# Three opening loads move from SyncE's DMA queue to ScalarE's

**Profiler page.** One profiled execution on the slowest core, in us unless ns is written; L12 is line 12 of the kernel. 1 busy time (PEld: TensorE's weight loads), 2 busy tenths in 40 slices (PEclk: granted clock), 3 DMA queues, 4 the chain that ended last, 5 costly groups with the idle time before them and its releaser, 6 DMA issues.

```text
span 233.8 us, 4363 instructions; the slowest of 8 cores (232.1 to 233.8 us)
## 1 busy us (share of the span) xinstructions
PE 215.8 (92%) x1769; PEld 162.9 (70%) x1769; DVE 133.6 (57%) x295; ACT 116.8 (50%) x226; POOL 55.6 (24%) x59
## 2 busy tenths in 40 slices
PE   3999999899999999999997889999999999997992
PEld 2553666677768786796664546878888798854992
DVE  0478997676885004457499697484424426644334
ACT  2032567323375213656468696626755464553444
POOL 1666159900000000000000000034427060195000
PEclk9999999999999999999999999999999999999998
DMA  6999986999469500000000000840000000000001
GB/s 160 260 288 332 351 298 202 318 296 317 168 205 303 213 3 0 0 3 1 3 0 3 3 0 0 185 192 0 0 0 3 0 0 3 3 1 0 3 0 45
DMA packets 3764, 24.32 MB, mean 104 GB/s; under 512 B 576, under 2 KB 1056, under 8 KB 2464
## 3 DMA queue, kind: packets, MB, share of 16 engines
q1 hardware_dynamic: 3744, 24.04, 32.9%
HBM read 23.77 MB, written 0.26 MB: 103 GB/s over the span
## 4 chain that ended last, share of the span: by engine, by line
PE 72%; ACT 13%; DVE 9%; DMA 3%; issue 2%; SPq 0%; DVEq 0%
PE ps L811 7%; PE ps L530 6%; PE ps L616 6%; PE ps L578 5%; PE ps L940 4%; PE ps L464 4%; PE ps L1027 4%; PE ps L825 3%; PE ps L502 3%; PE ps L490 3%; DMA S<-in_x_k 3%; PE ps L989 2%; ACT S L1276 2%; PE ps L667 2%; PE ps L587 2%
## 5 line engine op out<-in xcount | busy, mean ns | idle before, releaser
L1069 ACT ACTIVATE S<-ps 128x512 f32<-128x512 f32 x36 | 21.1, 593 | 35.2 <-PE ps L464 13.3
L411 POOL TENSOR_TENSOR S_r<-S,S_r 128x1024 fp32r<-128x1024 f32 x4 | 9.6, 2401 | 119.6 <-ACT S_r L1354 119.6
L811 PE MATMUL ps<-HL_r,S_r 128*128 128x256 f32 x136 | 18.4, 284 | 0.8 <-ACT HL_r L1241 0.6
L811 PEld LDWEIGHTS ps<-HL_r,S_r 128*128 128x128 f32 x136 | 16.9, 189 | 1.9 <-issue 1.4
L530 PE MATMUL ps<-first,S 128*128 128x256 f32 x64 | 15.6, 387 | 0.3 <-ACT first L1073 0.3
L490 PE MATMUL ps<-S,VT 128*64 128x256 f32 x128 | 15.8, 387 | 0.0
L578 PEld LDWEIGHTS ps<-S 128*64 128x64 f32 x384 | 12.2, 137 | 3.9 <-issue 3.9
L940 PE MATMUL ps<-OT,S 128*128 128x256 f32 x64 | 14.5, 379 | 0.0
L616 PE MATMUL ps<-S,OT 128*128 128x256 f32 x64 | 14.4, 381 | 0.0
L1690 DVE SCALAR_TENSOR_TENSOR OT<-ps,late,OT 128x256 f32<-128x256 f32 (+1 forms) x14 | 6.8, 484 | 12.6 <-ACT OT L1250 12.6
L578 PE MATMUL ps<-S 128*64 128x64 f32 (+1 forms) x384 | 13.9, 225 | 0.1
(11 more groups left out here) (235 smaller groups left out, 468.2 us busy)
## 6 DMA issues: line engine op xcount, KB each, us to landing
S<-in_x_q SPq DMA_DIRECT2D x2, 2048.0 KB, 18.6
S<-in_x SPq DMA_DIRECT2D x1, 3072.0 KB, 13.5
S<-in_l_o SPq DMA_DIRECT2D x1, 3072.0 KB, 23.7
S<-in_x_o SPq DMA_DIRECT2D x2, 1024.0 KB, 16.8
S<-in_l_comp SPq DMA_DIRECT2D x1, 2048.0 KB, 14.3
S<-in_f SPq DMA_DIRECT2D x1, 2048.0 KB, 10.5
S<-in_x_v SPq DMA_DIRECT2D x1, 1024.0 KB, 13.8
S<-in_l_up SPq DMA_DIRECT2D x1, 1024.0 KB, 17.1
```

The lines of the kernel that those rows point to most:

```text
L411: g.tensor_tensor(x1q_lo[:, :, cut], x1q_w[:, :, cut], x1q_hi[:, :, cut].bitcast(F32), ALU.subtract).then_inc(q1_wlo, 1)
L811: last = mm(ps[:, 2 + 2 * s + j % 2, 0:CN], w[s][:, k, j * P:(j + 1) * P], x[:, k, :], start=n == 0 and k == 0, stop=n == len(gu) - 1 and ...
L1069: act_(dst, bank(b), ACT.Copy).then_inc(step_free[b], 1)
```

**Timings so far.**

| what | value |
|---|---|
| time, median of 3 runs | 236.0 us (235.89 to 236.74) |
| the profiled execution | 235.61 us |
| its span on the slowest core | 233.8 us (all cores 232.1 to 233.8) |
| TensorE busy | 215.8 us, 92% of the span |
| VectorE, ScalarE, GpSimd busy | 133.6, 116.8, 55.6 us |
| share of the chain that ended last | TensorE 72%, ScalarE 13%, VectorE 9%, DMA 3% |
| DMA, first three of 40 slices | busy 6, 9, 9 tenths; 160, 260, 288 GB/s |

**Task.**

```python
# self attention of layer 0 (x: 32 x 64 x 256, 16 heads of 16)
q = x @ Wq.T;  k = x @ Wk.T;  v = x @ Wv.T      # one key and value head for all
attn = softmax(rope(q) @ rope(k).T * scaling + causal) @ v
x = layernorm(x + attn @ Wo.T)
# cross attention of layer 0 (ctx: 32 x 64 x 128, 16 heads of 128)
k = rmsnorm(ctx @ Wk_x)                         # Wk_x: 128 x 2048, does not need x
v = ctx @ Wv_x
...
```

**Modification.** SyncE no longer issues `early` and the first two parts of `x0_k`. ScalarE issues them, on its own DMA queue, ahead of its table load. The loads' sizes, destinations and semaphores stay as they are. SyncE's queue goes from `first` straight to `a0_qrot`.

```diff
@@ SyncE
             load(first[:], a["first"], d_first)
-            load(early[:], a["early"], d_early)
-            for half in range(2):
-                load(xk_w[:, 512 * half:512 * half + 512], a["x0_k"][:, 512 * half:512 * half + 512], d_xk[half])
             load(view(S6, 0, 1536), a["a0_qrot"], d_a0)
             load(xk_w[:, 1024:2048], a["x0_k"][:, 1024:2048], d_xk[2])
             load(view(S1, 2048, 2048), a["x0_v"], d_xv)
@@ ScalarE
+            act.dma_start(early[:], a["early"]).then_inc(d_early, 16)
+            for half in range(2):
+                act.dma_start(xk_w[:, 512 * half:512 * half + 512], a["x0_k"][:, 512 * half:512 * half + 512]).then_inc(d_xk[half], 16)
             act.preload_act_table_set("natural_log_exp_and_others")
```

**Effect.** New time over old: 1.0109, so slower.

The changed kernel took 238.64 us (238.16 to 239.40, 4 runs) against 236.12 us of the kernel before (4 runs): the ratio is 1.0109, with a 95% interval of 1.0079 to 1.0138. It is slower by some 2.5 us, more than the range of 235.5 to 238.2 us allowed. In a few executions two or more cores ran at a lower granted clock (0.88 in one of the kernel before, which took 254.71 us); the ratios and the means over all runs leave these out, so a ratio is not exactly the quotient of the two medians beside it.

What follows compares the result with a forecast made beforehand. The prediction took the chain from the first key-weight half through key products to query projection, with TensorE's opening on `first` as other gate, to bound the kernel. Key products at 9.1 instead of 8.34 gave 236.0 + 0.8 = 236.8 us, range 235.5 to 238.2.

Steps and rivals of the forecast that it cites:

- The gain was capped: At the start of the key products: an earlier key-weight half is worth at most 8.34 - 7.85 = 0.49 us, TensorE being busy.
- the landing of `first`: At TensorE's opening: `first` shares the engines with `early`, lands at 4.8 instead of 3.8 us; opening groups end at 8.85 us.
- The bound that the prediction drew: At the opening loads: `first` lands between 3.8 us and 5.9 us, where `early` landed before the change.
- the landing of the first key half: Before the key products: running beside 768 KB of query weights, it lands perhaps at 9.1 instead of 8.21 us; chain 0.8 us longer.
- little slack behind the key products: From key products into the query projection at 14.79 us: little slack takes back the 0.8 us of delay.
- no rival gate: At the query projection (14.79 us): the query weights' last product ends at 13.27 us, 1.5 us before it.
- The table load: On ScalarE at the start: pushed behind the three issues, it costs nothing, as ScalarE has no other work that early.
- The rival, two queues that fill each other's gaps: At the opening loads: `first` lands at 3.8, key half before 7.85; 235.5 us, inside half a per cent (within 0.5%: 0.52).

**Why the prediction was right in direction and wrong in size.**

The measured outcome was 1.0109 times the time before (238.64 against 236.12 us). **Its main cause is the move of the two key-weight halves: on a second DMA queue they travel beside SyncE's query weights instead of ahead of them, and land 3.2 us later.** With them `first`, the load with which TensorE opens, lands later too. On one chip, moving `early` alone cost 0.5 us (ratio 1.0021) and moving the halves too cost 3.0 us (1.0128), so the halves make 2.5 of the 3.0 us. On another chip the halves stayed on ScalarE's queue, but SyncE issued nothing behind `first` until the first half had landed: the half then landed at 6.7 us instead of 10.6, no core waited for it, and the loss fell from 1.0149 to 1.0059, what was left being the shared `first` and a new wait for loads issued later.

That the halves are late because the loads beside them have longer rows is shown in part. In one microsecond the trace counts 43 packets on SyncE's queue and 45 on ScalarE's, a packet being about a row (what a load brings to one partition), but 0.19 MB against 0.08. With the query weights cut into rows of 2 KB instead of 6, the half landed at 9.3 us instead of 10.5 and the loss was 1.0067, but there the counts were not equal (113 to 80 in one microsecond of one core).

- **The gain was capped, as forecast.** The prediction said that an earlier key half is worth at most 0.49 us, as TensorE is busy with `first` until 7.85 us. No gain appeared at all; the half landed later, not earlier.
- **The first term that failed is the landing of `first`.** The prediction foresaw that it would share the engines with `early`, and took 4.8 us, between the old landings of the two. It landed at 6.1 us on average (4.3 before) and at 7.5 on the slowest core. The bound that the prediction drew, the old landing of `early` at 5.9, was no bound: with the other queue at work, `early` itself landed at 7.6 us on that core.
- **The second is the landing of the first key half.** The prediction put it "perhaps at 9.1", 0.9 us later than before, and the key products 0.8 us later. It landed at 10.5 us on average and 12.4 on the slowest core, and the key products started 2.5 us later on average (10.77 against 8.27): 1.8 us because TensorE started later, the rest because five of eight cores then waited for the half. The reason given, that the half would run beside the 768 KB of query weights instead of ahead of them, was the right one; it landed within 0.8 us behind those query weights on all eight cores. Only the size was missing: 9.1 us was a guess without rows to work it out from.
- **A late `first` costs less than it is late.** The prediction saw little slack behind the key products, and said that the query weights were no rival gate, as their rotation ended 1.5 us before the query projection. That held on the core that was read, and after the change. But in another profile of the kernel before, three of eight cores waited at the projection for these weights, by 0.2 to 2.1 us. With `early` alone moved, on the same chip, TensorE started 1.1 us later and the cross attention's query products only 0.65 us later (43.83 against 43.18), and the time rose by 0.5 us: one core was left with that wait, of 0.7 us.
- **One core's rows stood for eight.** The sum was made from the slowest core of the profile before, where `first` lands at 3.8 us. After the change `first` lands anywhere from about 5 to 7.5 us, and the slowest core sets the time: over all runs on one chip the mean of the cores rose by 2.1 us (233.74 to 235.85), the slowest core by 2.9 (234.91 to 237.82).
- **The table load cost nothing, as forecast.** It ended at 3.41 us on the slowest core, and ScalarE's first work there came at 16.34.
- **The rival, two queues that fill each other's gaps, did not happen.** With `first` on ScalarE's queue and all the rest on SyncE's, `first` still landed 0.2 us behind `early` on every core (ratio 1.0030): the two loads finished together, whichever queue each was on.

Not settled: why `first` lands later still when the key halves move as well (TensorE started at 6.36 us against 5.54 with `early` alone, on one chip), since the load that it pairs with is the same in both. With SyncE's loads behind `first` held back, TensorE started at 5.67 us against 6.30 for the change on that chip, which points to these loads; but the two profiles with `early` alone moved differ by 0.4 us themselves, and it was not tried by itself. So how the 2.5 us of the halves divide between `first` and the half is known only roughly, about evenly by the profiles.

**What to carry to other kernels.**

A second DMA queue brought no gain here; its loads took turns with the first queue's, about row for row in the changed kernel. Put loads on it only if none of them is on the critical path, or if nothing else that is long will be in flight beside them: an order of need on one queue is a priority, and two queues give it away. Before moving a load, list what will be in flight beside it and compare rows as well as bytes; and read the landing times on every core, and in more than one profile, because the slowest core sets the time.

**What the runs showed of the hardware that was not expected.**

- Two loads of 128 rows that started together on the two queues finished together, whatever their bytes: `first` (400 KB) and `early` (228 KB) landed 0.2 us apart on all eight cores. The Trainium skill, DMA: Bandwidth & Descriptors, section "Issuing engines are not separate DMA queues", says that issuing from several engines saves the issue time alone; here the key half was issued earlier (1.16 instead of 1.63 us), and landed 3.2 us later on average.
- A queue that started late, behind a long backlog of the other, first waited and only then took turns. With ScalarE's loads issued at 4.5 us, when SyncE had issued six behind `first`, no packet of theirs moved before 8 us on one core and 11 us on another, and the kernel took 246.26 us.
- The start of the unaltered kernel differs between executions: its cross-attention query products began at 42.68 us in one profile and at 43.18 in another (means of the cores), while from there to the end all profiles took 190.4 us. In the second, three cores waited up to 2.1 us for the query weights, in the first none. A shift of half a microsecond at the start needs both kernels on one chip.
